# Zero fills on ACT and later on POOL, the fp4 weight work in steps, spills by operand, the first split and f tiles ahead of other work

## The edit

In the lists: POOL no longer fills qs and ks of batch 0; ACT fills qs of batch 0 as its first step and ks of batch 0 after the second batch's turned x. POOL fills batch 1's tiles after the second split, one of them behind the first scaled values, and it no longer waits for the normalised x before a fill. POOL takes the first rstd right behind the zero fill of f_vs, ahead of the constants, and splits q before k. The fp4 weight work on DVE is ten steps: four ahead of the first batch's rests of q and k, six behind the second batch's apply. PE turns the fp4 weights behind the second batch's projections, DVE copies them behind that batch's rests, and the ring banks follow. The spill of q and of k are steps of their own, each waiting for its own third part; the transfer that writes the rows of minus one stands behind the second spill.

```diff
 STAGE1_SP = """
-    f_spill:0 f_stack:0.0-2 minus:0 f_spill:1 f_stack:1.0-2 a_spill:0 a_stack:0.0-2 rows:0.0-2 a_spill:1 rows:0.3
-    a_stack:1.0-2 rows:1.0-2 f_spill:2 rows:1.3 f_stack:2.0-2 f_spill:3 f_stack:3.0-2
+    f_spill:0.0-1 f_stack:0.0-2 f_spill:1.0-1 minus:0 f_stack:1.0-2 a_spill:0.0-1 a_stack:0.0-2 rows:0.0-2
+    a_spill:1.0-1 rows:0.3 a_stack:1.0-2 rows:1.0-2 f_spill:2.0-1 rows:1.3 f_stack:2.0-2 f_spill:3.0-1 f_stack:3.0-2
 """
 STAGE1_POOL = """
-    zeros:0 constants:0 scale:0 pad:0 split_k:0 split_q:0 scale:1 pad:1 split_q:1 split_k:1 values:0.0-7 values:1.0
...
+    zeros:0 scale:0 scale:1 constants:0 split_q:0 split_k:0 split_q:1 split_k:1 pad:1.0 values:0.0 pad:1.1
+    values:0.1-7 values:1.0 z1:0 values:1.1 z2:0 scale:2 values:1.2 split_q:2 values:1.3 split_k:2 values:1.4-6
...
 STAGE1_ACT = """
-    xT:0 f_q:0 f_k:0 f_v:0 xT:1 f_q:1 f_k:1 f_v:1 f_exps:0.0-63 f_exps:1.0-4 f_u:0 f_exps:1.5-15 zT:0 f_exps:1.16-19
...
+    pad:0.0 xT:0 f_q:0 f_k:0 f_v:0 xT:1 pad:0.1 f_q:1 f_k:1 f_v:1 f_exps:0.0-63 f_exps:1.0-4 f_u:0 f_exps:1.5-15 zT:0
...
 STAGE1_DVE = """
-    f_stats:0.0 f_apply:0 f_stats:1.0 f_q:0 f_k:0 w4_quantise:0.0 a_weights:0 f_apply:1 w4_copy:0.0 f_q:1 f_k:1
...
+    f_stats:0.0 f_apply:0 f_stats:1.0 w4_quantise:0.0-3 f_q:0 f_k:0 f_apply:1 w4_quantise:0.4-9 a_weights:0 f_q:1
+    f_k:1 w4_copy:0.0 f_max:0.0-10 f_invert:0.0 f_max:0.11-17 f_invert:0.1 f_max:0.18-25 f_invert:0.2 f_max:0.26-34
...
 STAGE1_PE = """
-    f_xT:0 f_q:0 f_k:0 f_v:0 a_weights:0 w4:0.0-2 f_xT:1 f_q:1 f_k:1 f_v:1 f_scores:0.0-14 f_av:0.0-1 f_scores:0.15-21
+    f_xT:0 f_q:0 f_k:0 f_v:0 a_weights:0 f_xT:1 f_q:1 f_k:1 f_v:1 w4:0.0-2 f_scores:0.0-14 f_av:0.0-1 f_scores:0.15-21
...
-        padded = sem("padded")
+        padded = [sem(f"padded{i}") for i in range(NB)]
...
-                sp.wait_ge(padded, 2 * NB)
+                for b in range(NB):
+                    sp.wait_ge(padded[b], 2)
                 for t in ks:
                     sp.dma_start(t[MROW:P, :, :], minus[:, :].unsqueeze(1).broadcast_to([PARTS, H, SEQ])).then_inc(minus_rows, 16)
 
-            def spill(layer, n, p):
+            def spill(n, p, w):
 
                 b = n % NB
-                for w in "qk":
-                    sp.wait_ge(part3[w], p + 1)
-                sp.dma_start(scr_k[b].rearrange("j p t -> p j t"), parts["k"][:, :, :]).then_inc(spilled["k"], 16)
+                sp.wait_ge(part3[w], p + 1)
+                if w == "k":
+                    sp.dma_start(scr_k[b].rearrange("j p t -> p j t"), parts["k"][:, :, :]).then_inc(spilled["k"], 16)
+                    return
...
-                        sp.wait_ge(padded, 2 * (n + 1))
+                        sp.wait_ge(padded[b], 2)
...
-            def pad(b):
-
-                pool.wait_ge(xn_done, NT)
-                for t in (qs[b], ks[b]):
-                    pool.memset(t[:, :, :].bitcast(U32), 0).then_inc(padded, 1)
+            def pad(b, i):
+
+                pool.memset((qs, ks)[i][b][:, :, :].bitcast(U32), 0).then_inc(padded[b], 1)
...
+            def pad(b, i):
+
+                act.activation((qs, ks)[i][b][:, :, :].rearrange("p h t -> p (h t)").bitcast(F32),
+                               neg_half[:, 0:1].broadcast_to([P, H * SEQ // 2]), ACT.Copy, scale=0.0).then_inc(padded[b], 1)
+
...
-def w4_quantise(dve, w4):
+def w4_quantise(dve, w4, i):
 
...
+    if i == 0:
+        dve.wait_ge(w4["loaded"], 16 * W4_LOADS)
+        dve.tensor_reduce(amax[:, :, 0], blocks(raw), AX.X, ALU.max, apply_absolute_value=True).then_inc(chain, 1)
...
+    if i == 9:
+        dve.wait_ge(chain, 9)
+        dve.tensor_tensor(blocks(y), blocks(y), over(scale), ALU.mult).then_inc(chain, 1)
```

More of the change, by code:

```diff
@@ new lines @@
+    values:0.1-7 values:1.0 z1:0 values:1.1 z2:0 scale:2 values:1.2 split_q:2 values:1.3 split_k:2 values:1.4-6
+    max:0.0 values:1.7 z1:1 max:0.1 causal:0.0 z2:1 causal:0.1-2 scale:3 causal:0.3-5 max:0.2 split_q:3 split_k:3
+    causal:0.6 max:0.3 causal:0.7-11 max:1.0-1 causal:1.0 scale:4 causal:1.1-2 max:1.2 split_q:4 split_k:4
+    causal:1.3-5 max:1.3 causal:1.6-11 values:2.0-2 scale:5 values:2.3 split_q:5 split_k:5 values:2.4-7 values:3.0
+    z1:2 values:3.1 z2:2 values:3.2-7 q_scale:0 z1:3 divide_x:0 z2:3 scale_x:0
@@ L96 @@
-    f_v:2 a_exps:1.30-39 f_exps:2.0 a_u:1.2 f_exps:2.1-8 a_u:1.3 f_exps:2.9-14 cT:1 f_exps:2.15-34 xT:5 f_exps:2.35-36
-    f_q:3 f_exps:2.37 f_k:3 f_exps:2.38-39 f_v:3 f_exps:2.40-63 f_exps:3.0-6 f_u:2 f_exps:3.7-12 zT:2 f_exps:3.13-63
-    gelu:2 f_u:3 zT:3 gelu:3 q_xT:0
+    pad:0.0 xT:0 f_q:0 f_k:0 f_v:0 xT:1 pad:0.1 f_q:1 f_k:1 f_v:1 f_exps:0.0-63 f_exps:1.0-4 f_u:0 f_exps:1.5-15 zT:0
+    f_exps:1.16-19 gelu:0 f_exps:1.20-27 xT:2 f_exps:1.28-29 a_q:0 f_exps:1.30 a_k:0 f_exps:1.31-63 mT:0.0 f_u:1
@@ new lines @@
+    a_exps:0.0-2 zT:1 a_exps:0.3-5 mT:0.1 a_exps:0.6-9 gelu:1 a_exps:0.10-19 xT:3 a_u:0.0 a_q:1 mT:0.2 a_k:1
+    a_exps:0.20-23 a_u:0.1 a_exps:0.24-28 mT:0.3 a_exps:0.29 a_u:0.2 a_exps:0.30-39 a_u:0.3 mT:1.0 cT:0 mT:1.1
+    a_exps:1.0-9 xT:4 a_exps:1.10-11 f_q:2 f_k:2 mT:1.2 a_exps:1.12-18 a_u:1.0 a_exps:1.19-23 mT:1.3 a_exps:1.24-28
+    a_u:1.1 a_exps:1.29 f_v:2 a_exps:1.30-39 f_exps:2.0 a_u:1.2 f_exps:2.1-8 a_u:1.3 f_exps:2.9-14 cT:1 f_exps:2.15-34
+    xT:5 f_exps:2.35-36 f_q:3 f_exps:2.37 f_k:3 f_exps:2.38-39 f_v:3 f_exps:2.40-63 f_exps:3.0-6 f_u:2 f_exps:3.7-12
@@ L99 @@
+    zT:2 f_exps:3.13-63 gelu:2 f_u:3 zT:3 gelu:3 q_xT:0
 """
 STAGE1_DVE = """
-    f_stats:0.0 f_apply:0 f_stats:1.0 f_q:0 f_k:0 w4_quantise:0.0 a_weights:0 f_apply:1 w4_copy:0.0 f_q:1 f_k:1
-    f_max:0.0-10 f_invert:0.0 f_max:0.11-17 f_invert:0.1 f_max:0.18-25 f_invert:0.2 f_max:0.26-34 f_invert:0.3
-    f_max:0.35-41 f_invert:0.4 f_max:0.42-49 f_invert:0.5 f_max:0.50-58 f_invert:0.6 f_max:0.59-63 f_max:1.0-1
-    f_invert:0.7 f_max:1.2-12 f_invert:1.0 f_max:1.13-15 wo:0 f_invert:1.1 f_max:1.16-18 ff:0 f_max:1.19-25 f_x:0.0
@@ L105 @@
[L105 to L114, removed]
@@ L115 @@
-    f_max:3.51-58 f_invert:3.6 f_max:3.59-63 f_invert:3.7 f_x:2.0 q_stats:0 wo:3 q_apply:0 scales_x:0 ff:3 round_x:0
-    f_x:3.0
+    f_stats:0.0 f_apply:0 f_stats:1.0 w4_quantise:0.0-3 f_q:0 f_k:0 f_apply:1 w4_quantise:0.4-9 a_weights:0 f_q:1
+    f_k:1 w4_copy:0.0 f_max:0.0-10 f_invert:0.0 f_max:0.11-17 f_invert:0.1 f_max:0.18-25 f_invert:0.2 f_max:0.26-34
+    f_invert:0.3 f_max:0.35-41 f_invert:0.4 f_max:0.42-49 f_invert:0.5 f_max:0.50-58 f_invert:0.6 f_max:0.59-63
+    f_max:1.0-1 f_invert:0.7 f_max:1.2-12 f_invert:1.0 f_max:1.13-15 wo:0 f_invert:1.1 f_max:1.16-18 ff:0
@@ new lines @@
+    f_max:1.19-25 f_x:0.0 a_stats:0.0 f_max:1.26-27 a_apply:0 f_invert:1.2 f_max:1.28-31 a_q:0 f_max:1.32-33
+    f_invert:1.3 f_max:1.34 a_k:0 f_max:1.35-41 f_invert:1.4 f_max:1.42-52 f_invert:1.5 f_max:1.53-61 a_max:0.0-4
+    f_invert:1.6 a_max:0.5-8 f_max:1.62 a_max:0.9 f_max:1.63 a_max:0.10-11 f_invert:1.7 a_max:0.12-20 wo:1 a_max:0.21
+    ff:1 a_max:0.22-27 a_v:0 a_max:0.28 f_x:1.0 a_stats:1.0 a_apply:1 a_max:0.29-35 a_q:1 a_k:1 a_max:0.36-43
+    a_u:0.0-1 a_v:1 a_u:0.2 a_max:1.0-21 a_u:0.3 a_max:1.22-28 a_x:0 f_stats:2.0 a_max:1.29-30 f_apply:2 a_max:1.31-34
@@ new lines @@
+    f_q:2 f_k:2 a_max:1.35-43 a_u:1.0-1 f_max:2.0-6 a_u:1.2 f_max:2.7-10 f_invert:2.0 f_max:2.11-14 a_u:1.3
+    f_max:2.15-18 f_invert:2.1 a_x:1 f_max:2.19-25 f_invert:2.2 f_max:2.26-29 f_stats:3.0 f_max:2.30-31 f_apply:3
+    f_invert:2.3 f_max:2.32-38 f_q:3 f_max:2.39 f_k:3 f_invert:2.4 f_max:2.40-49 f_invert:2.5 f_max:2.50-58
+    f_invert:2.6 f_max:2.59-63 f_max:3.0-1 f_invert:2.7 f_max:3.2-11 f_invert:3.0 f_max:3.12 wo:2 f_max:3.13-17
+    f_invert:3.1 ff:2 f_max:3.18-26 f_invert:3.2 f_max:3.27-33 f_invert:3.3 f_max:3.34-42 f_invert:3.4 f_max:3.43-50
@@ L117 @@
+    f_invert:3.5 f_max:3.51-58 f_invert:3.6 f_max:3.59-63 f_invert:3.7 f_x:2.0 q_stats:0 wo:3 q_apply:0 scales_x:0
+    ff:3 round_x:0 f_x:3.0
 """
 STAGE1_PE = """
-    f_xT:0 f_q:0 f_k:0 f_v:0 a_weights:0 w4:0.0-2 f_xT:1 f_q:1 f_k:1 f_v:1 f_scores:0.0-14 f_av:0.0-1 f_scores:0.15-21
+    f_xT:0 f_q:0 f_k:0 f_v:0 a_weights:0 f_xT:1 f_q:1 f_k:1 f_v:1 w4:0.0-2 f_scores:0.0-14 f_av:0.0-1 f_scores:0.15-21
     f_av:0.2-3 f_scores:0.22-30 f_av:0.4-5 f_scores:0.31-38 f_av:0.6-7 f_scores:0.39-45 f_av:0.8-9 f_scores:0.46-54
@@ L462, in _ @@
                 if step == "f_spill":
-                    spill("f", n, F_PASS[n])
+                    spill(n, F_PASS[n], "qk"[i])
                 if step == "f_stack":
@@ L466, in _ @@
                 if step == "a_spill":
-                    spill("a", n, A_PASS[n])
+                    spill(n, A_PASS[n], "qk"[i])
                 if step == "a_stack":
@@ L570, in _ @@
                 if step == "pad":
-                    pad(n)
+                    pad(n, i)
                 if step == "constants":
@@ L698, in _ @@
             for step, n, i in steps(STAGE1_ACT):
+                if step == "pad":
+                    pad(n, i)
                 if step == "xT":
@@ L923, in _ @@
```

(28 more changed lines are left out.)

## What the kernel has to compute

```python
x = x + 0.5 * _L0_ffn_ref(_layernorm(x), Wq, Wk, Wv, Wo, Wff)            # f: softmax attention without mask, two norms, gelu
x = x + _L0_attn_ref(_layernorm(x), in_proj_w, in_proj_b, out_proj_w, out_proj_b)   # a: causal softmax attention
x = x + 0.5 * _L0_ffn_ref(_layernorm(x), Wq, Wk, Wv, Wo, Wff)            # f again
x = x + 0.5 * _L1_ffn_ref(x, w_gate, w_up, w_down)                       # fp4 gated ffn
x = x + _L1_attn_ref(_layernorm(x), ...)                                 # linear attention and MLP
x = x + 0.5 * _L1_ffn_ref(x, w_gate, w_up, w_down)

def fp4_quant_dequant(x):            # blocks of 16, of x and of the weights
    scale = jnp.maximum(jnp.max(jnp.abs(xb), axis=-1, keepdims=True) / 6.0, 1e-12)
    idx = jnp.searchsorted(_MID, jnp.abs(xb / scale))
    return (_GRID[idx] * jnp.sign(xb / scale) * scale).reshape(shape)
```

## The kernel as it stood

| what | us |
|---|---|
| time, median of 3 runs | 514.73 (514.46 to 515.26) |
| profiled execution, its own time | 516.32 |
| span of the core shown (slowest of 8) | 514.3 |
| busy in the span: DVE, PE, ACT, POOL | 413.7, 372.1, 310.8, 176.0 |
| spill of k, of q: issue to landing, median | 3.7, 5.2 |

### Profiler output for the unedited kernel

One profiled execution on the slowest core, in us unless ns is written; L12 is line 12 of the kernel. 1 busy time (PEld: TensorE's weight loads), 2 busy tenths in 40 slices (PEclk: granted clock), 3 DMA queues, 4 the chain that ended last, 5 costly groups with the idle time before them and its releaser, 6 DMA issues. The chain is left out here.

```text
span 514.3 us, 6835 instructions; the slowest of 8 cores (509.9 to 514.3 us)
## 1 busy us (share of the span) xinstructions
PE 372.1 (72%) x2023; PEld 165.0 (32%) x2023; DVE 413.7 (80%) x928; ACT 310.8 (60%) x797; POOL 176.0 (34%) x244
## 2 busy tenths in 40 slices
PE   2338878868799978899978788735475646587576
PEld 1222222311145444443322222123355113265345
DVE  4989899979898829965999999876986699745983
ACT  1108999888839660689989989933233423342242
POOL 7812000112015431353012010033544689813553
PEclk9757999969899999999999999985597555688778
DMA  4445410002410233034104500000100000000001
GB/s 114 103 116 161 140 46 1 2 1 82 140 46 4 75 84 112 3 84 134 52 0 106 163 1 1 2 0 16 46 2 1 0 0 0 0 3 0 0 1 41
DMA packets 18158, 24.19 MB, mean 47 GB/s; under 512 B 3751, under 2 KB 15402, under 8 KB 17258
## 3 DMA queue, kind: packets, MB, share of 16 engines
q1 hardware_dynamic: 18122, 23.76, 16.7%
HBM read 16.74 MB, written 6.82 MB: 46 GB/s over the span
## 5 line engine op out<-in xcount | busy, mean ns | idle before, releaser
L603 ACT ACTIVATE exps<-ring,f_negmax 128x512 f32<-128x512 f32 x256 | 173.0, 784 | 15.3 <-DVE f_negmax L792 14.0
L792 DVE TENSOR_REDUCE f_negmax<-ring 128x1 f32<-128x512 f32 x256 | 157.0, 676 | 15.4 <-PE ring L988 15.2
L988 PE MATMUL ring<-qs,ks 125*128 125x512 bf16 x256 | 85.8, 399 | 29.5 <-ACT exps L603 26.9
L603 ACT ACTIVATION_READ_ACCUMULATOR exps<-ring,f_negmax 128x1 f32 x256 | 77.9, 304 | 0.0
L999 PE MATMUL f_av<-exps,f_vs 128*32 128x512 f32 x512 | 67.5, 624 | 5.7 <-POOL f_vs L524 5.7
L524 POOL TENSOR_TENSOR f_vs<-f_v,f_inv 128x64 f32<-128x64 f32 x32 | 9.4, 294 | 141.8 <-DVE f_inv L799 141.8
L988 PEld LDWEIGHTS ring<-qs,ks 125*128 125x128 bf16 x256 | 21.7, 97 | 109.2 <-ACT exps L603 96.3
L878 DVE TENSOR_REDUCE a_mx<-ring 128x1 f32<-128x384 f32 (+3 forms) x88 | 50.0, 630 | 7.2 <-PE ring L1017 7.0
L1015 PE MATMUL ring<-ks,qs 125*128 125x128 bf16 (+3 forms) x128 | 29.5, 312 | 3.5 <-DMA qs<-scratch_q 1.9
L1636 ACT ACTIVATE s_hm<-s_hm,s_minus_magic 128x352 f32<-128x352 f32 x16 | 9.4, 589 | 27.1 <-DVE s_hm L1766 26.9
L1943 PE MATMUL s_hT<-ident,s_hq 128*128 128x128 f32 (+1 forms) x48 | 11.2, 359 | 16.1 <-ACT s_hqT L1645 8.7
(11 more groups left out here) (248 smaller groups left out, 751.2 us busy)
## 6 DMA issues: line engine op xcount, KB each, us to landing
ks<-scratch_k SPq DMA_DIRECT2D x36, 96.0 KB
qs<-scratch_q SPq DMA_DIRECT2D x36, 96.0 KB
ks<-scratch_k SPq DMA_DIRECT2D x18, 192.0 KB
qs<-scratch_q SPq DMA_DIRECT2D x18, 192.0 KB
scratch_k<-parts_k SPq DMA_DIRECT2D x6, 384.0 KB, 3.7
scratch_q<-parts_q SPq DMA_DIRECT2D x6, 384.0 KB, 5.2
scratch_q<-parts_q SPq DMA_DIRECT2D x6, 256.0 KB, 5.2
x<-in_L_attn_x SPq DMA_DIRECT2D x2, 256.0 KB, 3.9
```

The source lines that it names most:

```text
L603: act.activation(pt[q % NBUF][:, j, i * SEQ:(i + 1) * SEQ], bank("f_scores", n, r), ACT.Exp, bias=f_negmax[:, r % 16:r % 16 + 1], accum_ou ...
L792: dve.tensor_reduce(f_negmax[:, r % 16:r % 16 + 1], bank("f_scores", n, r), AX.X, ALU.max, negate=True).then_inc(f_max_done, 1)
L988: pe.matmul(dst, ks[b][0:MROW, h, kb * P:(kb + 1) * P], qs[b][0:MROW, h, :], start=True, stop=True).then_inc(f_sc_pe, 1)
```

## A guess before measuring

The prediction took waits in the opening, then ACT's stream, as the bound. First maxima about 12.5 us earlier, less about one for late landings, was written as 514.7 - 12 = 502.7 us, 8 times in 10 between 500.0 and 507.0.

## On the chip

New time over old: 0.9766, so faster.

The kernel after takes 502.91 us (median of 4 runs, 500.97 to 504.75) against 514.95 us for the kernel before (4 runs on the same chip, 514.46 to 515.26). The ratio is 0.9766, with a 95% interval of 0.9746 to 0.9785: 12.0 us less. The four times of the kernel after lie in two pairs (500.97 and 501.50, 504.33 and 504.75), so a difference against its median is good to about 2 us. The spans of the eight cores lay between 509.9 and 514.3 us before and lie between 496.4 and 499.2 us after. Executions in a slower state, with the cores of one die over 1% longer at a lower clock, are left out of every time given here: one of the kernel before and one of the kernel that fills ks three times.

What follows compares the result with a forecast made beforehand.

Steps and rivals of the forecast that it cites:

- The opening is bound by waits: Opening: no useful work fills it; first scores wait for the first four stack heads and for DVE and PE, both late.
- DVE's long operation over 1120 columns is stretched by the fills: Opening, DVE: 6.17 us with a POOL fill running, 0.74 for the next of the same size; about 5.4 us goes away.
- The second batch's apply, ahead of the long fp4 steps: Opening, DVE: the whole fp4 chain stood ahead of this apply, making DVE and PE late; no separate size given.
- The rstd ahead of the constants: Opening, POOL: the change takes away the first rstd's wait behind the constants, about 1.5 us.
- DVE's steps: Opening, DVE: fp4 steps end near 23.5 us, second batch's rests near 26.5, weight copies near 28.
- The stack: Opening: split ready near 16.5 us, spills landed near 20.5, first six stack transfers issued by 25, landed near 28.
- for late landings: Allowance of about one microsecond taken off the gain that passes through to the time.
- The sum: Whole kernel: first maxima about 12.5 us earlier, less about one; written as 514.7 - 12 = 502.7 us.
- The shift passes through nearly whole: Behind the first scores: ACT is busy 56.7 of 58 us and everything later hangs on it, so the gain passes through.
- Two POOL fills in the stretch behind the first scores: Behind the first scores: two POOL fills of 3.5 us fall where POOL has 5.07 busy of 58 us.
- The way to slower: After the opening: PE's lower clock nearly doubles matmuls; 30 us of that loses about 15, near 517 us; slower 0.03.

## Looking back

### Why the prediction was right

The measured cause: DVE takes the first maxima of the scores 12.8 us earlier (30.3 us instead of 43.1 on the median core), everything behind them takes as long as before to within a microsecond on that core, and the time falls by 12.0 us. Most of the earlier start goes when the zero fills are put back ahead of the splits on POOL in the new kernel: the first maxima then come at 40.45 us and the time rises from 502.91 to 512.39 us. Moved alone in the old kernel the fills bring 6.3 us, half of the gain.

Point by point, with what the prediction said first:

- **The opening is bound by waits, and DVE's long operation over 1120 columns is stretched by the fills: right, and shown.** The prediction priced this at 5.4 us. With nothing changed in the old kernel but batch 1's two fills moved behind the second split, the operation took 0.74 us instead of 6.17, the first maxima came 5.45 us earlier and the kernel took 509.86 us. The Trainium skill, "SBUF — State Buffer", section "Who interferes with whom", says that a DVE instruction in a two-port mode and a GpSimd instruction lock each other out for a whole instruction, while ScalarE waits for nobody and a tensor_tensor with two SBUF inputs is hindered only by a GpSimd instruction that reads. The traces agree, though no row tells in which mode an operation ran: the stretched operation ends at 28.86 us, 0.6 behind the end of the second fill (24.75 + 3.51); a tensor_tensor that started at 21.33 us beside a fill took 1.32 us, the same as its like with no fill running (1.33); and beside ACT's fill, from 18.68 to 22.29 us in the kernel after, the same tensor_scalar took 0.74. The rows of the kernel before:

```profile
21.31 3.51 POOL L498 MEMSET qs<- 128x4096 uint32 x1
21.33 1.32 DVE L1243 TENSOR_TENSOR a_expsA<-a_expsA,w_inv 128x1120 f32<-128x1120 f32 x1
...
22.69 6.17 DVE L1246 TENSOR_SCALAR a_expsB<-a_expsA 128x1120 uint32<-128x1120 uint32 x1
24.75 3.51 POOL L498 MEMSET ks<- 128x4096 uint32 x1
```

- **The second batch's apply, ahead of the long fp4 steps, frees PE and DVE: right, and the smaller part.** With the fp4 order put back in the new kernel, and ACT's fill of ks taken one step earlier so that the stack did not wait for it, the first maxima came 3.7 us later and the kernel took 505.61 us, 2.7 more.
- **The rstd ahead of the constants, about 1.5 us: right in size in the trace (5.86 instead of 7.22 us, 1.4), not isolated.** Between the old kernel with all fills moved (36.65 us to the first maxima) and the new one with the fp4 order put back (34.0) lie 2.65 us that belong to this, to the order of the splits, and to the spills by operand; the last alone moved the first maxima by 0.45. In the rows of these two kernels the second batch's apply starts at 27.95 and 25.58 us: 1.4 of the 2.4 between them are there when the fp4 steps start (16.90 and 15.47), and 0.9 is the operation over 70 columns, which now runs behind the splits and takes 0.20 us instead of 1.14.
- **DVE's steps: each about 1 us late.** Forecast were the end of the fp4 steps near 23.5 us, of the rests near 26.5, of the copies near 28; measured 24.3, 27.7 and 29.1.
- **The stack: the step that was sized worst.** The prediction had the last part of the split ready near 16.5 us, the spills landed near 20.5, and the first six stack transfers issued by 25 and landed near 28. The split was ready at 16.84, the first stack transfer was issued at 22.38, the sixth was out at 26.90, and the scores that wait for the last of them ran at 29.58. Two terms were short. The last spill takes 4.7 us from issue to landing, not 4.0 (shown with ACT's fill done earlier, where the first stack transfer still started only at 21.55). And ACT's fill of ks takes 3.61 us and ends at 22.29, later than the spills; the prediction had named ACT's fills but not priced this wait. First maxima near 29 became 30.22 on the slowest core; the allowance of one microsecond "for late landings" nearly covered it.
- **The sum: its terms add up to a little less than was written.** About 12.5 us earlier, less one for late landings, is 11.5 and not 12. The 12.0 us that were measured go with 12.8 on the median core and 11.7 on the slowest core of each kernel (41.90 to 30.22), and the four times of the new kernel spread over 3.8 us, so that the median fell within 0.2 us of the forecast is luck in part.
- **The shift passes through nearly whole: right, and shown.** Adding 7.2 us of fill on ACT ahead of the stack and nothing else moved the first maxima by 6.9 us and the time by 7.0. In eight kernels the time less the start of the first maxima is 471.6 to 473.7 us.
- **Two POOL fills in the stretch behind the first scores, where POOL is nearly idle: right.** They run from 28.84 and from 37.41 us, and the maxima beside them take 0.61 us each, as before.
- **The way to slower, scores at PE's lower clock that make PE the limit for 30 us: it did not come about.** The granted clock in the kernel after is 0.75 from 30 to 35 us and 0.66 from 35 to 40, so it was partly at the 1.2 GHz level, and it is back at 1.00 from 40 on:

```profile
30.00:35.00 5.00, 4.07 (x11) 1.08 (x9) 4.78 (x8) 4.05 (x13) 2.35 (x1) 0.75 0.58 173
35.00:40.00 5.00, 4.40 (x20) 0.92 (x20) 4.35 (x9) 5.00 (x16) 2.83 (x2) 0.66 0.86 273
40.00:50.00 10.00, 8.10 (x50) 2.22 (x48) 8.88 (x17) 9.63 (x29) 1.50 (x3) 1.00 0.38 101
```

(Busy us of PE, PEld, DVE, ACT and POOL, then clock, DMA share, GB/s.) Even at 0.66 ACT was busy for 5.00 of 5 us: PE kept up with it. A matmul of the scores took 0.61 and 0.58 us in the median of these two stretches and 0.38 from 40 to 50 us: 1.6 times as long at most, not nearly double. The kernel before had its own such stretch, with a clock of 0.71 from 40 to 50 us.

What the prediction did not see is that the two parts need each other. In the old order moving the fills was worth 6.3 us (515.49 to 509.23), in the new one 9.5 (512.39 to 502.91), and the rest of the change without the fills only 2.45 (514.84 to 512.39). The new order puts four small fp4 steps ahead of the first batch's rests and the second batch's apply right behind them; with the fills back on POOL the slowest core's second of these steps took 8.40 us instead of 0.20 and its apply 8.64 instead of 1.95. The prediction added up positions of the new kernel, where both are moved at once, so this did not touch its sum.

### What to carry to other kernels

A DVE row several times as long as its like, ending just behind a POOL row, was a wait in disguise here (6.17 us against 0.74): it does not show as idle time. Look for such rows first and move the POOL work to an engine or a time where nobody waits. Reorder DVE after that, since a new order exposed other operations to the fills here. Where all later work hangs on one stream, as it does here, a microsecond of the opening is a microsecond of the time: find the two or three things that the first of that stream waits for and bring them to the same moment.

### What the runs showed of the hardware

- A held DVE operation is not sure of its turn between two POOL instructions that follow each other. On all eight cores the operation of the kernel before, started near 22.7 us, waited for both fills and took 6.17 us: on the slowest core it had waited for 2.1 us when the first fill ended (21.31 + 3.51 = 24.82), and still waited for the second, whose row starts at 24.75. With the fills put back on POOL under the new order, one operation, started at 10.96 us, waited through two small memsets (from 11.15) and both big fills, for 8.40 us; but on six of eight cores the apply got in between batch 1's two fills (5.02 us), and on two it did not (8.64 and 9.49 us). The Trainium skill, same page and section, lets the issue order decide who blocks; in the first two cases POOL's next instruction went ahead of a DVE operation that had been waiting before it ran, and there the measurement decides. What lets DVE in between two POOL instructions stays open.
- A zero fill of 128x4096 words takes 3.60 us on ACT and 3.51 on POOL, nearly the same price. On ACT it held no DVE operation: a tensor_scalar over 1120 columns took 0.74 us beside it, and 6.17 beside the fills on POOL. It still costs its place in ACT's own list: the second batch's first part of q started at 22.18 us, where PE was through with its product at 20.98.
- The split on POOL, which reads SBUF, stretched a DVE tensor_scalar over 70 columns that started 0.07 us behind it: 1.14 us instead of 0.20, ending 0.06 behind the split (20.44 and 20.38 us, kernel before).
